# Masks of the second attention pass: zeros selected by GpSimd instead of masked products on TensorE

## The chip, the cores and the metric

One core of a Trainium2 chip runs the whole program. The metric is the device time of one launch in microseconds (us), the median of several runs. PE is TensorE, PEld its weight loads, DVE VectorE, ACT ScalarE, POOL GpSimd, SP the queue that issues most transfers.

## What is computed

Two layers over 2048 tokens (8 sequences of 256) of width 128. Each layer normalises its input, and adds attention and a mixture of experts of the same normalised rows:

```python
xn = _layernorm(x)
x = x + _L0_attn_ref(xn, ...) + _L0_ffn_ref(xn, ...)   # 16 heads of 8, window of 32 either side; 8 experts, top 2, Gelu
xn = _layernorm(x)
x = x + _L1_attn_ref(xn, ...) + _L1_ffn_ref(xn, ...)   # 8 heads of 128 through a latent of 32, causal; 8 experts, top 1, relu

# layer 0 attention (chunks of w = 32 queries against 96 keys)
valid = (y >= xq) & (y <= xq + 2 * w) & (kpos >= 0) & (kpos < s)
scores = jnp.where(valid[None, None], scores, -jnp.inf)
probs = jax.nn.softmax(scores, axis=-1)
# layer 1 attention
scores = jnp.where(causal, scores, jnp.finfo(scores.dtype).min)
probs = jax.nn.softmax(scores, axis=-1)
```

## The kernel before

The sequences are taken in four pairs (`it` 0 to 3); b is the sequence in a pair. Layer n = 0 and then n = 1 run over all four pairs. A pair does two things interleaved: the attention of pair `it`, and a share of the layer's expert tiles (128 rows each): none in pair 0, 15 in pairs 1 and 2, 9 in pair 3 for layer 0; none, 8, 8 and 7 for layer 1.

Attention works in units: two heads, so 8 units a sequence in layer 0 and 4 in layer 1. A first pass ("A") forms masked scores and takes the row maxima; these are turned and stored as two more rows of the operand stack `qst`. The second pass ("B", `scores`) forms the scores again, transposed and with the maximum subtracted by those rows, into one of two double banks of the PSUM tile `S`; ScalarE writes the exponentials (`exponentials`, L778 and L781) into `pt`; the context ("C", `context`) multiplies them with the values and with ones, for the sums, into the PSUM tile `M`; VectorE divides (`normalise`, L1518 and L1520) and TensorE applies the output weights ("OUT", `attn_out`, L935); VectorE adds to `base`.

Masks of both passes are products: before each score matmul one of identity and a mask of 0 and -1e30 (`band`, `low` or `up`, in `cb`) starts the accumulation. Every such product has line L829, the helper `acc_`.

The order is written out by `schedule`: a list of half steps, two to an expert tile step t. TensorE does w1(t), the first half step, the transposes of the hidden rows of t-1, w2(t-2), the second half step. ScalarE does the rows of t+1, Gelu of t, the first half step, the rounding copy of the hidden rows of t-1 (`round_hidden`, L766), the second half step. In pairs 0 and 3 of layer 0 the second pass stands alone: pair 0 has no tiles, and in pair 3 it follows the tile loop. GpSimd scatters rows: at the start of a layer 32 or 16 indirect transfers of rows to their experts (L633), then in each pair one per tile, the weighted result of the tile back to its tokens (L644). After layer 0's last pair it adds half of the scattered rows to `base` (L652, L654). Its queue is in order.

SP refills the stacks for the next pair (L510) once the last unit of a sequence has been scored (`b_done`), and after those issues it loads rows for expert tiles (L493).

The order of the second pass of layer 0:

```python
second = [[B(0, 0), B(0, 1)], [B(0, 2), B(0, 3)], [B(0, 4), B(0, 5)], [B(0, 6), B(0, 7)], [C(0, 0)],
          [B(1, 0), B(1, 1)], [OUT(0), B(1, 2), B(1, 3)], [B(1, 4), B(1, 5)], [B(1, 6), B(1, 7)], [C(1, 0)]]
```

Of the kernel before, what the change touches and what calls it, by code (L numbers as in the profile page):

```python
# [19 lines left out]
I32 = mybir.dt.int32  # L20
# [22 lines left out]
MADE = (2, 3)  # L43

# [36 lines left out]
CB, CB_ALL = columns(ident=P, band=2 * KW, low=P, up=P, before=P, ones=P)  # L81
# [3 lines left out]
def constants():  # L85
# [26 lines left out]
    b[:, CB["up"]:CB["up"] + P] = np.where(p[None, :] >= p[:, None], 0, NEG)  # L112
# [47 lines left out]
def schedule(n, it, tiles):  # L160

    nu = (8, 4)[n]
    B, C = (lambda b, u: ("B", (b, u))), (lambda b, c: ("C", (b, c)))
    MT, OUT = (lambda b: ("MT", b)), (lambda b: ("OUT", b))
# [24 lines left out]
    for i, x in enumerate(first):  # L189
        spread[i * m // len(first)].append(x)  # L190
    return head, spread + second + [[]] * tail


def build(nc, d, out):

    ctx = ExitStack()
    with ctx:
# [156 lines left out]
        def layer_sems(n):  # L354
            names = ("m_full m_free a_done max_done mneg_hi mneg_done b_done exp_done rden_done "
                     "xt_done x_t x_hi xsplit_done w1_done gelu_done at_done at_copied w2_done y_done scatter_go").split()
            l = Names()
            (l.m_full, l.m_free, l.a_done, l.max_done, l.mneg_hi, l.mneg_done, l.b_done,
# [245 lines left out]
        def _(pool):  # L604
# [20 lines left out]
            for n in range(2):  # L625
# [11 lines left out]
                def pair(it, tiles):  # L637
                    if not tiles:
                        return
                    for t in range(tiles):  # L640
                        k = t % NSLOT
                        pool.wait_ge(l.y_done, tile_count(n, it, t) + 1)
                        pool.sem_inc(l.scatter_go, 1)
                        pool.indirect_dma_start(ytok[n], bass.IndirectOffsetOnAxis(ap=xrow[:, k, P:P + 1].bitcast(I32), axis=0),  # L644
                                                ys[:, t % YSLOT, :], None).then_inc(l.row_back[k], 16)
# [13 lines left out]
        def _(act):  # L659
# [56 lines left out]
            for n in range(2):  # L716
# [13 lines left out]
                def pair(it, tiles):  # L730
# [37 lines left out]
                    def exponentials(b, u):  # L768

                        act.wait_ge(l.b_done, 2 * nu * it + nu * b + u + 1)  # L770
                        b2 = 2 * (u % 2)
# [36 lines left out]
                    else:  # L808
                        for t in range(tiles + 2):
# [5 lines left out]
                            if 1 <= t <= tiles:  # L815
                                round_hidden(t - 1)
# [7 lines left out]
        def _(pe):  # L824
# [94 lines left out]
            for n in range(2):  # L919
# [21 lines left out]
                def pair(it, tiles):  # L941
# [70 lines left out]
                    def scores(b, u):  # L1012

                        i = b * nu + u
                        if u == 0:
# [7 lines left out]
                        q0, b2 = b * SEQ, 2 * (u % 2)  # L1023
                        for t in range(2):
                            o = S[:, b2 + t, :]
                            if n == 0:
                                o = o[:, 0:2 * KW].rearrange("p (x q) -> p x q", x=2)
                                band = cb[:, CB["band"] + KW * t:CB["band"] + KW * (t + 1)].unsqueeze(1).broadcast_to([P, 2, KW])
                                acc_(o, identb, band, start=True)
                                x_ = acc_(o, kst[0:KROWS + 2, u // 2, q0 + t * P:q0 + (t + 1) * P],  # L1030
                                          qst[0:KROWS + 2, 2 * u:2 * u + 2, q0 + W0 * t:q0 + W0 * t + KW], stop=True)
                            else:
# [3 lines left out]
                                up = cb[:, CB["up"]:CB["up"] + P].unsqueeze(1).broadcast_to([P, 2, P])  # L1036
                                acc_(o[:, :, 0:P], identb, up, start=True)
                                x_ = acc_(o, kst[0:KROWS + 2, kv, q0 + t * P:q0 + (t + 1) * P],
                                          qst[0:KROWS + 2, 2 * u:2 * u + 2, q0 + t * P:q0 + SEQ], stop=True)
                        x_.then_inc(l.b_done, 1)  # L1040

                    def context(b, c):

                        o = use_m(f"C{b}{c}")
                        pe.wait_ge(l.exp_done, 2 * nu * it + nu * b + nu // NC[n] * (c + 1))
                        if n == 0:
                            for i in range(4):
# [15 lines left out]
                        x_.then_inc(l.m_full, 1)  # L1063
# [46 lines left out]
                    def attend(steps, p=it + 1):  # L1110
                        for kind, g in steps:
# [10 lines left out]
                            elif kind == "B":  # L1122
                                scores(*g)
                            elif kind == "C":
# [44 lines left out]
        def _(dve):  # L1169
# [262 lines left out]
            for n in range(2):  # L1432
# [18 lines left out]
                def pair(it, tiles):  # L1451
# [77 lines left out]

                    def gate(t):  # L1530
# [23 lines left out]
                    head, spread = schedule(n, place_of(it), tiles or T)  # L1554
                    spread = behind(spread)
# [65 lines left out]
```

## Time and profile before

| | |
|---|---|
| median of 3 runs | 568.54 us (566.27 to 570.76) |
| profiled execution, its own time | 571.09 us |
| profiled execution, span | 569.1 us |
| mean granted TensorE clock | 0.894 of full speed |
| TensorE, VectorE, ScalarE, GpSimd busy | 80%, 53%, 41%, 24% |

The span runs from the first to the last instruction of the execution. Busy time counts instructions that compute, not waits. A matmul's end is modelled, and matmuls are pipelined, so two that follow each other overlap in the timeline; the distance of their starts is the better measure. A row of the chain of waits gives its start, its length and what ran; the chain is followed back from the last instruction to whatever released each step.

### The profile page before, as it was taken

How to read it: one execution, taken by the hardware profiler on the slowest of the kernel's cores; microseconds unless marked ns; L12 is line 12 of the kernel's file. 1: busy time of each engine (PE TensorE's matmuls, PEld its weight loads, DVE VectorE, ACT ScalarE, POOL GpSimd, SP SyncE). 2: the span in 40 equal slices, each digit the busy share in tenths (PEclk: the TensorE clock that was granted, in tenths of full speed). 3: DMA queues.
4: the chain of work that ended last, by engine and by line, in shares of the span. 5: the costliest groups of instructions: out<-in, count | busy, mean ns of one | idle time of the engine just before them, and what ended most of it. 6: DMA issues, size and time to landing. Idle time of an engine off the chain costs nothing.

```text
span 569.1 us, 11780 instructions
## 1 busy us (share of the span) xinstructions
PE 456.1 (80%) x4063; PEld 362.8 (64%) x4094; DVE 300.8 (53%) x732; ACT 235.3 (41%) x412; POOL 134.8 (24%) x139
## 2 busy tenths in 40 slices
PE   1763987769998889989889886558689979988991
PEld 1452865548876668867768764446468768767761
DVE  6767881245522245512255529778456366356454
ACT  2422103335478444586454443512404613632530
POOL 8023776002221102221112231037001220220220
PEclk9965558989999979998999998956969998998997
DMA  7995797320133300132300080396830640470005
GB/s 243 205 120 158 212 147 173 64 44 25 41 106 75 77 16 27 38 106 75 81 10 27 24 225 2 98 231 184 225 69 22 185 105 6 128 160 11 17 16 152
DMA packets 74297, 55.90 MB, mean 98 GB/s; under 512 B 15085, under 2 KB 65656, under 8 KB 74248
## 3 DMA queue, kind: packets, MB, share of 16 engines
q1 hardware_dynamic: 70728, 47.95, 35.9%
q0 software_dynamic: 3520, 7.27, 4.2%
q8 instruction: 35, 0.57, 0.4%
q14 instruction: 14, 0.11, 0.1%
HBM read 32.98 MB, written 21.87 MB: 96 GB/s over the span
## 4 chain that ended last, share of the span: by engine, by line
PE 57%; DVE 16%; DMA 8%; ACT 7%; issue 6%; SPq 4%; POOL 1%; ACTq 0%; DVEq 0%; POOLq 0%
PE S L829 18%; PE XY L829 8%; PE M L829 8%; PE AT L1096 4%; SPq L510 3%; ACT pt L778 3%; PE HB L1084 2%; PE HB L1085 2%; PE HB L1088 2%; DVE mx L1492 2%; DMA tr<-xbuf 2%; DMA ytr<-ytok 2%; DVE vm L1518 2%; PE S L833 1%; PE XY L1076 1%
## 5 line engine op out<-in xcount | busy, mean ns | idle before, releaser
L644 POOL DMA_INDIRECT ytok<-tr x62 | 59.5, 960 | 330.7 <-DVE tr L1535 327.5
L829 PE MATMUL S<-cb 128*128 128x320 bf16 (+2 forms) x448 | 111.8, 303 | 22.0 <-ACT pt L778 6.9
L829 PE MATMUL S<-kst,qst 96*128 96x160 f32 (+2 forms) x384 | 88.1, 350 | 0.0
L829 PEld LDWEIGHTS S<-cb 128*128 128x128 bf16 x448 | 39.4, 106 | 52.9 <-issue 15.8
L829 PEld LDWEIGHTS S<-kst,qst 96*128 96x128 f32 x384 | 68.6, 235 | 3.7
L829 PE MATMUL XY<-wt,ah 128*128 x496 | 66.5, 277 | 1.6 <-ACT ah L766 1.6
L829 PE MATMUL S<-qst,kst 98*128 98x320 f32 (+1 forms) x192 | 65.2, 427 | 0.0
L829 PEld LDWEIGHTS XY<-wt,ah 128*128 128x128 f32 x496 | 60.2, 192 | 3.5 <-issue 3.4
L829 PE MATMUL M<-pt,vm 128*32 128x160 f32 (+2 forms) x768 | 48.2, 320 | 14.7 <-DVE cn L1520 6.6
L1492 DVE TENSOR_REDUCE mx<-S 128x4 f32<-128x640 f32 x64 | 52.6, 823 | 12.0 <-PE S L829 11.7
L1535 DVE TENSOR_SCALAR tr<-XY,tr 128x128 f32<-128x128 f32 x62 | 21.7, 350 | 63.7 <-PE XY L829 63.3
L778 ACT ACTIVATE pt<-S 128x640 f32<-128x640 f32 x64 | 42.0, 708 | 25.0 <-PE S L829 24.9
L749 ACT ACTIVATE tr<-XY,gbt 128x128 f32<-128x128 f32 x39 | 17.9, 458 | 76.7 <-PE XY L1076 76.7
L829 PE MATMUL M<-pt,ones 128*32 128x160 f32 (+2 forms) x768 | 47.8, 317 | 0.0
L766 ACT ACTIVATE ah<-AT 128x512 f32<-128x512 f32 x62 | 37.1, 598 | 21.3 <-PE AT L1096 21.1
L633 POOL DMA_INDIRECT xbuf<-tr,sl x32 | 33.6, 1050 | 37.7 <-DVE tr L1369 28.3
L760 ACT ACTIVATE tr<-HB 128x512 f32<-128x512 f32 x62 | 36.6, 590 | 13.5 <-remote 9.9
L829 PEld LDWEIGHTS S<-qst,kst 98*128 98x128 f32 x192 | 39.4, 205 | 0.9
L829 PEld LDWEIGHTS M<-pt,vm 128*32 128x32 f32 x768 | 24.2, 113 | 23.2 <-DVE cn L1520 7.8
L1518 DVE RECIPROCAL vm<-M 128x256 f32<-128x256 f32 x16 | 28.1, 1758 | 20.5 <-PE M L829 20.5
L1096 PE MATMUL AT<-cf,tr 128*128 128x128 f32 x248 | 37.5, 273 | 0.1
L1528 DVE TENSOR_TENSOR trr<-tr,trr 128x128 fp32r<-128x128 f32 x39 | 11.4, 292 | 47.9 <-ACT trr L754 47.9
(242 smaller groups left out, 768.4 us busy)
## 6 DMA issues: line engine op xcount, KB each, us to landing
qst<-qd SPq DMA_DIRECT2D x24, 256.0 KB
tr<-xbuf SPq DMA_DIRECT2D x62, 65.0 KB, 2.5
kst<-kd SPq DMA_DIRECT2D x24, 128.0 KB
qst<-qd SPq DMA_DIRECT2D x96, 32.0 KB
ytr<-ytok SPq DMA_DIRECT2D x12, 256.0 KB, 4.7
xbuf<-trr SPq DMA_DIRECT2D x1, 2496.0 KB, 17.6
raw<-in_L_ffn_W SPq DMA_DIRECT2D x8, 256.0 KB, 4.5
wt<-in_L_ffn_W SPq DMA_DIRECT2D x8, 256.0 KB
```

Source lines behind the costliest of these rows:

```text
L510: sp.dma_start(f32(to), of).then_inc(s.stacked[b], 16)
L633: pool.indirect_dma_start(xbuf[n], bass.IndirectOffsetOnAxis(ap=sl[:, k, t:t + 1], axis=0), xs[n][k][:, t, :], None).then_inc(l.row_back[t ...
L644: pool.indirect_dma_start(ytok[n], bass.IndirectOffsetOnAxis(ap=xrow[:, k, P:P + 1].bitcast(I32), axis=0), ys[:, t % YSLOT, :], None).then ...
L749: act.activation(tx[:, 0, :], XT, ACT.Identity, scale=gbt[:, 0, bass.ds(tile, 1)], bias=gbt[:, 1, bass.ds(tile, 1)]).then_inc(l.x_t, 1)
L760: act.activation(a[:, t % 2, :], HB[:], func).then_inc(l.gelu_done, 1)
L766: act.activation(ah[:, t % 2, :], AT[:], ACT.Copy).then_inc(l.at_copied, 1)
L778: act.activation(pt[:, 2 * u * 2 * KW:2 * (u + 1) * 2 * KW].rearrange("p (t k) -> p t k", t=2), S[:, b2:b2 + 2, 0:2 * KW], ACT.Exp, scale= ...
L829: return mm_(o, w, x, start=start, stop=stop, skip_group_check=True)
L1096: x_ = nc.tensor.transpose(AT[:, c * P:(c + 1) * P], a[:, t % 2, c * P:(c + 1) * P], ident)
L1492: V.tensor_reduce(mx[:, b, 2 * u:2 * u + 2, :].rearrange("p x t -> p t x"), S[:, b2:b2 + 2, 0:2 * KW].rearrange("p t (x k) -> p t x k", x= ...
L1518: V.reciprocal(rden[n][:, 0:SEQ], src[:, SEQ:2 * SEQ]).then_inc(l.rden_done, 1)
L1535: V.tensor_scalar(ys[:, t % YSLOT, :], YP, weight, None, ALU.mult).then_inc(l.y_done, 1)
```

## The change

1. Second pass, both layers: `scores` issues no mask products; the score matmul starts the accumulation itself. The constant `up` goes.
2. GpSimd gets `mask(b, j)`: after the exponential of a unit it writes zeros where the mask forbids. In layer 0 these are two selects of 2 x 2 x 128 elements a partition, the second after a wait for the first, since their columns overlap; in layer 1 two of 2 x 128 without a wait between. Contexts wait for `masked` in place of `exp_done`.
3. In GpSimd's queue a tile's scatter stands two steps later in its loop, between the masks of the step's two half steps. In layer 0's pair 3 all masks follow the tile loop, and the adds to `base` follow the masks.
4. Layer 0 takes its units in the order 0, 2, 4, 6, 1, 3, 5, 7, and the context in two halves: "CA" after the sixth unit (it needs the first four), the rest one half step after the eighth. The output product moves to the third half step of the next sequence.
5. In tile steps of layer 0 that hold exponentials (four in pair 1, four in pair 2) VectorE makes the rounding copy of the hidden rows, not ScalarE.

```diff
+UNITS = ((0, 2, 4, 6, 1, 3, 5, 7), (0, 1, 2, 3))
...
-        second = [[B(0, 0), B(0, 1)], [B(0, 2), B(0, 3)], [B(0, 4), B(0, 5)], [B(0, 6), B(0, 7)], [C(0, 0)],
-                  [B(1, 0), B(1, 1)], [OUT(0), B(1, 2), B(1, 3)], [B(1, 4), B(1, 5)], [B(1, 6), B(1, 7)], [C(1, 0)]]
+        second = [[B(0, 0), B(0, 1)], [B(0, 2), B(0, 3)], [B(0, 4), B(0, 5), CA(0)], [B(0, 6), B(0, 7)],
+                  [B(1, 0), B(1, 1), C(0, 0)], [B(1, 2), B(1, 3)], [B(1, 4), B(1, 5), OUT(0)], [B(1, 6), B(1, 7), CA(1)], [], [C(1, 0)]]
...
                 def pair(it, tiles):
+                    def mask(b, j):
+                        i = 2 * NU[n] * it + NU[n] * b + j
+                        u = UNITS[n][j]
+                        pool.wait_ge(l.exp_done, i + 1)
+                        pool.sem_inc(l.mask_go, 1)
+                        if n == 0:
+                            old, new = pt0[:, u, :, :, 0:P], pt0[:, u, :, :, WIN:KW]
+                            pool.affine_select(old, old, [[-WIN, 2], [0, 2], [1, P]], ALU.is_ge, 0.0, base=WIN,
+                                               channel_multiplier=-1).then_inc(l.half_masked, 1)
+                            pool.wait_ge(l.half_masked, i + 1)
+                            pool.sem_inc(l.mask_go, 1)
+                            pool.affine_select(new, new, [[WIN, 2], [0, 2], [-1, P]], ALU.is_ge, 0.0, base=0,
+                                               channel_multiplier=1).then_inc(l.masked, 1)
+                        else:
+                            for kt in range(2):
+                                d_ = pt1[:, u, 2 * SEQ * kt:2 * SEQ * kt + 2 * (SEQ - kt * P)].rearrange("p (x q) -> p x q", x=2)[:, :, 0:P]
+                                x_ = pool.affine_select(d_, d_, [[0, 2], [1, P]], ALU.is_ge, 0.0, base=0, channel_multiplier=-1)
+                            x_.then_inc(l.masked, 1)
...
-                    for t in range(tiles):
-                        k = t % NSLOT
-                        pool.wait_ge(l.y_done, tile_count(n, it, t) + 1)
...
+                    for t in range(tiles + 2):
+                        attend(spread[2 * t])
+                        if t >= 2:
+                            k = (t - 2) % NSLOT
+                            pool.wait_ge(l.y_done, tile_count(n, it, t - 2) + 1)
+                            pool.sem_inc(l.scatter_go, 1)
+                            pool.indirect_dma_start(...)
+                        attend(spread[2 * t + 1])
+                    for x in spread[2 * (tiles + 2):]:
+                        attend(x)
...
-                                acc_(o, identb, band, start=True)
                                 x_ = acc_(o, kst[0:KROWS + 2, u // 2, q0 + t * P:q0 + (t + 1) * P],
-                                          qst[0:KROWS + 2, 2 * u:2 * u + 2, q0 + W0 * t:q0 + W0 * t + KW], stop=True)
+                                          qst[0:KROWS + 2, 2 * u:2 * u + 2, q0 + W0 * t:q0 + W0 * t + KW], start=True, stop=True)
...
-                    def context(b, c):
-                        o = use_m(f"C{b}{c}")
-                        pe.wait_ge(l.exp_done, 2 * nu * it + nu * b + nu // NC[n] * (c + 1))
+                    def context(b, c, half=1):
+                        o = M[:] if n == 0 and half else use_m(f"C{b}{c}")
+                        pe.wait_ge(l.masked, 2 * nu * it + nu * b + (nu // NC[n] * (c + 1) if half else nu // 2))
                         if n == 0:
-                            for i in range(4):
+                            for i in (2 * half, 2 * half + 1):
...
+                    def copy_hidden(t):
+                        dve.wait_ge(l.at_done, tile_count(n, it, t) + 1)
+                        dve.wait_ge(l.w2_done, buffer_count(n, it, t))
+                        V.tensor_copy(ah[:, t % 2, :], AT[:]).then_inc(l.at_copied, 1)
...
                             attend(spread[2 * t])
+                            if 1 <= t <= tiles and copies[t]:
+                                copy_hidden(t - 1)
                             if t >= 2:
                                 gate(t - 2)
```

## Rows read from the trace of the kernel before

**Rows 1.** The page: busy time by engine; chain that ended last, by engine.
```profile
PE 456.1 (80%) x4063; PEld 362.8 (64%) x4094; DVE 300.8 (53%) x732; ACT 235.3 (41%) x412; POOL 134.8 (24%) x139
...
PE 57%; DVE 16%; DMA 8%; ACT 7%; issue 6%; SPq 4%; POOL 1%; ACTq 0%; DVEq 0%; POOLq 0%
```

**Rows 2.** Chain of waits, pair 0's end (start us, us, what).
```profile
99.95 1.77 DVE cn L1518
101.74 0.44 DVE cn L1520
...
107.26 0.31 SPq L510
...
118.94 0.93 PE M L935 x4
```

**Rows 3.** Chain of waits, second pass of pair 1.
```profile
165.10 1.30 ACT pt L778 x2
...
191.92 4.53 PE M L829 x128
```

**Rows 4.** Chain of waits, end of pair 3.
```profile
325.54 3.48 DMA ytok<-tr
...
329.46 4.53 DMA ytr<-ytok
...
334.07 1.28 POOL base L652
...
339.33 0.70 DVE base L1422
...
346.17 6.27 PE M L829 x128
```

**Rows 5.** Timeline of POOL: last row scatter of layer 0, last tile scatter.
```profile
95.09 0.96 POOL L633 DMA_INDIRECT xbuf<-tr,sl  x1 [0.30 <-issue]
...
325.54 0.96 POOL L644 DMA_INDIRECT ytok<-tr  x1 [2.61 <-DVE tr L1535]
```

**Rows 6.** Stretches: length, busy us per engine, granted clock, DMA share, GB/s.
```profile
163.10:196.40 33.30, 29.82 (x402) 24.68 (x404) 5.14 (x11) 25.43 (x37) 5.33 (x6) 1.00 0.31 76
...
444.40:465.60 21.20, 19.32 (x227) 14.25 (x226) 9.13 (x14) 8.85 (x14) 4.27 (x5) 1.00 0.63 162
...
346.20:349.50 3.30, 3.30 (x56) 2.71 (x60) 3.13 (x7) 0.88 (x2) 2.50 (x2) 0.56 0.02 5
```

**Rows 7.** Groups by line and shape: count, busy us, mean ns, idle before.
```profile
L644 POOL DMA_INDIRECT ytok<-tr x62 | 59.5, 960 | 330.7 <-DVE tr L1535 327.5 <-issue 3.2
...
L652 POOL TENSOR_TENSOR base<-base,ytr 128x512 f32<-128x512 f32 x2 | 2.6, 1282 | 7.6 <-DMA ytr<-ytok 7.6
...
L607 POOL MEMSET cn<- 128x640 f32 x1 | 0.6, 622 | 0.0
...
L606 POOL MEMSET cn<- 128x128 f32 x1 | 0.2, 195 | 0.0
...
L778 ACT ACTIVATE pt<-S 128x640 f32<-128x640 f32 x64 | 42.0, 708 | 25.0 <-PE S L829 24.9
...
L766 ACT ACTIVATE ah<-AT 128x512 f32<-128x512 f32 x62 | 37.1, 598 | 21.3 <-PE AT L1096 21.1
...
L1465 DVE COPY vm<-S 128x512 f32<-128x512 f32 x4 | 2.7, 682 | 0.0
```

**Rows 8.** Timeline of PEld, first scores of pair 1's second pass.
```profile
163.15 0.10 PEld L829 LDWEIGHTS S<-cb 128*128 128x128 bf16 x1 [0.67 <-issue]
163.16 0.20 PEld L829 LDWEIGHTS S<-qst,kst 98*128 98x128 f32 x1
```

**Rows 9.** Timeline of PE, start of pair 3's last context.
```profile
346.17 0.48 PE L829 MATMUL M<-pt,vm 128*32 128x160 f32 x8 [3.19 <-DVE base L1449]
...
347.43 0.78 PE L829 MATMUL M<-pt,ones 128*32 128x160 f32 x8
347.97 0.78 PE L829 MATMUL M<-pt,vm 128*32 128x160 f32 x8
```

More of the change, by code:

```diff
@@ L80 @@
                      before128=E * E, slot0=1, expert=1)
-CB, CB_ALL = columns(ident=P, band=2 * KW, low=P, up=P, before=P, ones=P)
+CB, CB_ALL = columns(ident=P, band=2 * KW, low=P, before=P, ones=P)
 CI, CI_ALL = columns(dest0=NT, dest1=NT)
@@ L191, in schedule, with with_exponentials @@
     return head, spread + second + [[]] * tail
+def with_exponentials(n, spread, t):
+    return n == 0 and any(x[0] == "B" for steps in spread[2 * t:2 * t + 2] for x in steps)
 def build(nc, d, out):
@@ L354, in layer_sems @@
         def layer_sems(n):
-            names = ("m_full m_free a_done max_done mneg_hi mneg_done b_done exp_done rden_done "
+            names = ("masked half_masked mask_go m_full m_free a_done max_done mneg_hi mneg_done b_done exp_done rden_done "
                      "xt_done x_t x_hi xsplit_done w1_done gelu_done at_done at_copied w2_done y_done scatter_go").split()
             l = Names()
-            (l.m_full, l.m_free, l.a_done, l.max_done, l.mneg_hi, l.mneg_done, l.b_done,
+            (l.masked, l.half_masked, l.mask_go, l.m_full, l.m_free, l.a_done, l.max_done, l.mneg_hi, l.mneg_done, l.b_done,
              l.exp_done, l.rden_done, l.xt_done, l.x_t, l.x_hi, l.xsplit_done, l.w1_done,
@@ L638, in pair, with attend @@
+                    def attend(steps):
+                        for kind, g in steps:
+                            if kind == "B":
+                                mask(*g)
+                    head, spread = schedule(n, place_of(it), tiles or T)
                     if not tiles:
+                        for x in spread:
+                            attend(x)
                         return
-                    for t in range(tiles):
-                        k = t % NSLOT
-                        pool.wait_ge(l.y_done, tile_count(n, it, t) + 1)
-                        pool.sem_inc(l.scatter_go, 1)
-                        pool.indirect_dma_start(ytok[n], bass.IndirectOffsetOnAxis(ap=xrow[:, k, P:P + 1].bitcast(I32), axis=0),
-                                                ys[:, t % YSLOT, :], None).then_inc(l.row_back[k], 16)
+                    for t in range(tiles + 2):
[4 more added lines that the diff above has]
+                            pool.sem_inc(l.scatter_go, 1)
+                            pool.indirect_dma_start(ytok[n], bass.IndirectOffsetOnAxis(ap=xrow[:, k, P:P + 1].bitcast(I32), axis=0),
+                                                    ys[:, (t - 2) % YSLOT, :], None).then_inc(l.row_back[k], 16)
+                        attend(spread[2 * t + 1])
@@ L646, in _ @@
+                    for x in spread[2 * (tiles + 2):]:
+                        attend(x)
                 loop(pool, n, pair)
@@ L766, in round_hidden, with exponentials @@
                         act.activation(ah[:, t % 2, :], AT[:], ACT.Copy).then_inc(l.at_copied, 1)
-                    def exponentials(b, u):
-                        act.wait_ge(l.b_done, 2 * nu * it + nu * b + u + 1)
-                        b2 = 2 * (u % 2)
+                    def exponentials(b, j):
+                        act.wait_ge(l.b_done, 2 * nu * it + nu * b + j + 1)
+                        u, b2 = UNITS[n][j], 2 * (j % 2)
                         if n == 0:
@@ L814, in pair @@
                             attend(spread[2 * t])
-                            if 1 <= t <= tiles:
+                            if 1 <= t <= tiles and not with_exponentials(n, spread, t):
                                 round_hidden(t - 1)
@@ L1010, in turn_max, with scores @@
                         x_.then_inc(l.m_full, 1)
-                    def scores(b, u):
-                        i = b * nu + u
-                        if u == 0:
+                    def scores(b, j):
+                        i = b * nu + j
+                        u = UNITS[n][j]
+                        if j == 0:
                             pe.wait_ge(s.max_in[b], MAX_IN[n] + 16 * 2 * (it + 1))
@@ L1062, in context @@
                                                   pt1[:, 2 * c + i // 2, at:at + SEQ - kt * P], start=(kt == 0 and lo == 0), stop=(kt == 1))
-                        x_.then_inc(l.m_full, 1)
+                        if half:
+                            x_.then_inc(l.m_full, 1)
                     def weights_at(t):
@@ L1123, in attend @@
                                 scores(*g)
+                            elif kind == "CA":
+                                context(g, 0, 0)
                             elif kind == "C":
@@ L1554, in pair @@
                     head, spread = schedule(n, place_of(it), tiles or T)
+                    copies = [with_exponentials(n, spread, t) for t in range(tiles + 2)]
                     spread = behind(spread)
```

10 lines of the change are left out of this document (3 added, 7 removed).

## The prediction

> **What bounds the kernel now.** I read the page's busy shares first, to see who is full, then the chain of waits stage by stage, then GpSimd's own timeline, then the table of stretches. Over the whole span TensorE is busy 80% and GpSimd 24%, and the chain that ended last is 57% TensorE [rows 1]. These averages hide what matters here, because the change loads GpSimd in four places only: the second attention pass of layer 0 in pairs 0 to 3.
>
> In pair 0 (no expert tiles) the chain ends the pass with the last score unit: the queue of SP starts to refill the stacks at 107.26, then loads rows, and the output product of pair 0 comes at 118.94 [rows 2]. In pair 1 the pass runs from the first exponentials at 165.10 to the end of the last context at 191.92 + 4.53 = 196.45 [rows 3]. ScalarE is busy 25.4 us of these 33.3, TensorE 29.8, GpSimd only 5.3 [rows 6]. Pair 2 looks the same. In pair 3 the chain leaves attention altogether: the last scatter lands, the scattered rows are loaded back, **GpSimd adds them to base from 334.07**, and only then come VectorE's adds and statistics and at 346.17 the last context [rows 4]. So in pair 3 GpSimd's queue is itself on the path.
>
> GpSimd's queue is in order. It issues the last layer-0 row scatter at 95.09 for 0.96, so it is free at 96.05, when pair 0's exponentials of batch half 0 are nearly all done; in pair 3 it is free at 325.54 + 0.96 = 326.50 [rows 5].
>
> **The price of a mask.** No select stands in the trace. Each layer-0 unit gets two selects of 512 elements, and the second waits for the first. Below: a fill writes 640 elements in 622 ns and 128 in 195 [rows 7], so 0.83 ns an element and 0.52 us for 512. Above: an add of 512 elements, which reads two operands and writes one, takes 1.28 us [rows 7]. A select reads one and writes one, and compares, so neither row is nearer; I take the middle, 0.90. With 0.15 for the unit's two waits (my allowance) a unit costs m = 2 x 0.90 + 0.15 = 1.95 us, with ends 1.19 and 2.71. ScalarE makes a unit's exponential in 0.71 [rows 7], so outside the expert steps GpSimd is the slower one even at the low end.
>
> The Trainium skill (GPSIMD Engine Reference, section Elementwise — side-by-side cycle accounting) gives 769 ns for a tight loop over 512 elements without data-dependent branching; by it m would be 1.69 and the sum below about +41. No run here shows that loop.
>
> **What a late mask holds up.** A context used to wait for exponentials, now for `masked`. CA, the first half context, stands after unit 5 in TensorE's order, so the units 6 and 7, the hidden transposes and the second expert product queue behind its wait; after CA, unit 6 must be scored and exponentiated before its mask. A half context is 64 matmuls: 4.53 / 2 = 2.27 at the full clock [rows 3, 6]. After 3.19 us of idle TensorE ran the last context of pair 3 at a granted clock of 0.56, the lower level (1.2 GHz) for most of that stretch, with groups of eight 0.54 apart [rows 6, 9]; 64 matmuls then take 8 x 0.54 = 4.3. The waits here are longer than that idle, so I use 4.3. A score unit has two weight loads of 0.20 left [rows 8], doubled about 0.7 at the lower level (estimate), an exponential 0.71, handovers 0.1: from CA's release to unit 6's mask 5.8 us.
>
> **Pair 0.** GpSimd starts at 96.05. Four masks: 96.05 + 7.80 = 103.85. Unit 6 is ready at 103.85 + 5.8 = 109.65, later than six masks (107.75). Ten masks remain: 109.65 + 19.5 = 129.15. Then the second half context 4.3, reciprocal and product 1.77 + 0.44 [rows 2]: 135.7. The output product that stood at 118.94 waits for it: **+16.7**. At m = 1.19 the same steps end masks at 118.5, and the refill of the stacks decides instead: context 0 ends at about 111.3, six units and the output product follow by 115.5 against 107.26, +8. At 2.71: +27.
>
> **Pairs 1 and 2.** GpSimd starts when the first unit is exponentiated, about 165.8. Sixteen masks 31.2, four scatters of 0.96 in between [rows 7] 4.0 with their waits, and about 1.4 of waiting for exponentials behind ScalarE's table loads (estimate): 202.4, the half context 4.3: 206.7 against 196.45, **+10.2 each**. At m = 1.19 GpSimd needs 24 us in a pass of 31 and keeps up; TensorE still queues behind CA: about +1. At 2.71: +22.
>
> The eight copies that leave ScalarE cost it 0.60 each and VectorE 0.68 [rows 7]: 4 x 0.60 = 2.4 a pair off an engine that has 25.4 of 33.3 to do [rows 6]. The masks cost TensorE a weight load of 0.10 each [rows 8], 32 a pair, 3.2. Both are worth nothing while GpSimd ends last, and are priced in the cheap rival. VectorE is busy 5.1 of 33.3 there [rows 6], which hides the copies; without that cover they would cost 0.68 each. Units 4 and 6, exponentiated earlier, wait for the store of the next keys and queries, which is issued before the pass begins: nothing.
>
> **Pair 3.** Masks start at 326.50 behind the last scatter: 326.50 + 7.8 + 5.8 = 340.1 for unit 6, + 19.5 = 359.6 for the last. GpSimd's adds to base stand behind all sixteen in its queue: 359.6 against 334.07, **+25.5**, and VectorE's adds, statistics and the last context follow one to one [rows 4]. Its half contexts both come after that, as before. At m = 1.19: +15. At 2.71: +36.
>
> **Layer 1.** 64 products go, each at least a load of 0.10 [rows 8]: 6.4, of which pair 0's quarter waits for exponentials anyway. I take **-4** (ends 0 and -6.4). Its 16 selects of 256 elements a pass, at half the price some 7 us, fit beside GpSimd's 4.3 of 21.2 [rows 6]; if a context still caught one, it would cost one select, half a microsecond.
>
> **Sum.** 16.7 + 2 x 10.2 + 25.5 - 4 = +58.6. The profiled execution spans 569.1 and took 571.1, 2.6 above the median of 568.5, inside the runs' own spread. Against the median: 568.5 + 58.6 = **627 us**. Low end: 8 + 2 + 15 - 4 = +21, 589. High end: 27 + 44 + 36 - 4 = +103, 672.
>
> **The rivals.**
>
> *A one-input operation streams at line rate.* Then a select costs what the fill does, 0.52 to 0.6, and the two pairs with expert tiles hide it; only the queue in front of pair 0 and pair 3's adds cost: +21, 589 us. For it speak the fill rows, against it that a select compares each element. The Trainium skill (GPSIMD Engine Reference, section Engine selection) says that GpSimd is about half as fast as VectorE with two inputs and roughly at line rate with one; the two-input part agrees here, 1.28 against 0.69 to 0.70 for VectorE's adds in [rows 4].
>
> *Not slower: masks hide behind exponentials everywhere.* That needs m under ScalarE's 0.71, a select of at most 0.28. Place and price: pairs 1 and 2 gain the copies 2.4 and half of the 3.2, 4 each; layer 1 gains 4; pair 0 still waits for 96.05 + 4 x 0.7, about +4, and pair 3's adds for the last exponential, about +8. Sum 0, 568 us. The fill, which reads nothing, already takes 0.52, which speaks against it.
>
> *The select costs more than a two-input add*, say 2.0. Then m = 4.15, GpSimd alone sets all four passes: pair 0 +50, pairs 1 and 2 +45 each, pair 3 +59, layer 1 -4: +195, 764 us. Nothing in the rows speaks for it; nothing excludes it.
>
> **How the numbers follow.** Forecast (select 0.6 to 1.28) 0.60; line rate 0.20; dearer than an add 0.10; hidden 0.10. The range takes the first two, 588 to 673, and leaves out 0.20. About 1% is what a measurement of this kernel can tell from no change. Of the hidden case 0.06 lies within 1% and 0.04 is faster by more; all else is slower: 0.90.
>
> **What the changed profile would show.** A select of 512 elements at 0.90 (128 of them), GpSimd's busy time up from 134.8 by some 115 + 29 us; GpSimd masks without gaps in pair 3, then its adds to base about 25 us after where they stood relative to the last scatter; waits of TensorE's contexts for GpSimd, the longest in pair 0; lower clock after them; 256 mask products instead of 448, 8 copies on VectorE and 54 on ScalarE. I am wrong if a select is near 0.3, if contexts wait for ScalarE and not for GpSimd, or if the adds to base are not the chain's step in pair 3.

## The result, and the profile after

| | before | after |
|---|---|---|
| median | 568.6 us (566.3 to 570.8) | 607.0 us (603.7 to 611.5) |
| profiled execution: time, span | 571.1, 569.1 us | 603.7, 601.8 us |
| mean granted TensorE clock | 0.894 | 0.859 |

The changed kernel takes 1.068 of the time before (95% interval 1.058 to 1.078): it is slower, by 38.4 us. The forecast of 627 lay 20 us above, and the range, 588 to 673, holds the time. Some executions of a kernel fall into a slower state, and ratios leave these out; in e5 below that left two of four runs, so it has no ratio.

The page after, busy time by engine and the chain that ended last by engine:

```profile
PE 448.0 (74%) x3901; PEld 354.2 (59%) x3902; DVE 308.0 (51%) x740; ACT 230.6 (38%) x404; POOL 237.2 (39%) x331
...
PE 53%; DVE 16%; POOL 11%; issue 7%; ACT 5%; DMA 4%; SPq 3%; POOLq 0%; DVEq 0%; ACTq 0%
```

Against [rows 1] GpSimd's busy time rose by 102.4 us, and its share of the chain from 1% to 11%. TensorE lost 8.1 us of busy time, at a lower mean clock.

The groups of GpSimd by line (count, busy us, mean ns, idle before):

```profile
L655 POOL TENSOR_SCALAR_AFFINE_SELECT pt<-pt 128x512 f32<-128x512 f32 x64 | 40.8, 637 | 10.8 <-POOL pt L651 10.8
L651 POOL TENSOR_SCALAR_AFFINE_SELECT pt<-pt 128x512 f32<-128x512 f32 x64 | 40.6, 635 | 21.8 <-ACT pt L816 21.6
...
L660 POOL TENSOR_SCALAR_AFFINE_SELECT pt<-pt 128x256 f32<-128x256 f32 x64 | 23.6, 406 | 14.2 <-ACT pt L819 14.2
```

A select of 512 elements takes 0.635 us. The 10.8 us in front of the second ones are about 0.17 for each, its wait for the first. So one unit's mask, from start to start, is 1.40 us.

**Pair 0.** First masks and gaps on GpSimd's timeline, then the waiting contexts on TensorE's:

```profile
93.89 0.66 POOL L651 TENSOR_SCALAR_AFFINE_SELECT pt<-pt 128x512 f32<-128x512 f32 x1
...
105.90 0.64 POOL L651 TENSOR_SCALAR_AFFINE_SELECT pt<-pt 128x512 f32<-128x512 f32 x1 [3.60 <-ACT pt L816]
...
114.01 0.64 POOL L651 TENSOR_SCALAR_AFFINE_SELECT pt<-pt 128x512 f32<-128x512 f32 x1 [2.49 <-ACT pt L816]
...
121.77 0.64 POOL L655 TENSOR_SCALAR_AFFINE_SELECT pt<-pt 128x512 f32<-128x512 f32 x1 [0.16 <-POOL pt L651]
```

```profile
99.67 0.76 PE L867 MATMUL M<-pt,vm 128*32 128x160 f32 x8 [7.33 <-POOL pt L655]
...
108.78 0.76 PE L867 MATMUL M<-pt,vm 128*32 128x160 f32 x8 [1.84 <-POOL pt L655]
...
122.46 0.76 PE L867 MATMUL M<-pt,vm 128*32 128x160 f32 x8 [3.10 <-POOL pt L655]
```

The wait goes round in a ring. TensorE stands 7.33 us in front of the first half context, for masks. Units 6 and 7 stand behind it, so GpSimd then runs out of exponentials for 3.60 us. The second half context at 108.78 holds the next sequence's units in the same way, and GpSimd stands for another 2.49. The output product, at 118.94 before [rows 2], comes at 128.63. VectorE's division moved by more, 112.7 to 126.4. The difference is a wait that was there before: TensorE stood 4.68 us behind pair 0's last context for the rows of an expert tile. Behind the late masks it no longer does. First before, then after:

```profile
117.34 0.30 PE L1076 MATMUL XY<-cf,tr 128*128 128x128 f32 x1 [4.68 <-DMA tr<-xbuf]
```

```profile
126.21 0.33 PE L1112 MATMUL XY<-cf,tr 128*128 128x128 f32 x1
...
128.63 0.71 PE L973 MATMUL M<-wo,cn 128*128 128x128 f32 x4 [1.41 <-DVE cn L1558]
```

**Pair 1**, TensorE and then GpSimd in the second pass:

```profile
183.17 0.53 PE L867 MATMUL M<-pt,vm 128*32 128x160 f32 x8 [4.31 <-POOL pt L655]
...
188.57 0.83 PE L867 MATMUL S<-qst,kst 98*128 98x320 f32 x4
...
193.83 0.76 PE L867 MATMUL M<-pt,vm 128*32 128x160 f32 x8 [2.71 <-POOL pt L655]
...
212.01 0.48 PE L867 MATMUL M<-pt,vm 128*32 128x160 f32 x8 [2.01 <-POOL pt L655]
```

```profile
176.18 0.63 POOL L651 TENSOR_SCALAR_AFFINE_SELECT pt<-pt 128x512 f32<-128x512 f32 x1 [2.35 <-ACT pt L816]
...
189.94 0.97 POOL L679 DMA_INDIRECT ytok<-tr  x1 [4.13 <-ACT pt L816]
...
195.22 0.64 POOL L651 TENSOR_SCALAR_AFFINE_SELECT pt<-pt 128x512 f32<-128x512 f32 x1 [1.45 <-ACT pt L816]
...
200.63 0.97 POOL L679 DMA_INDIRECT ytok<-tr  x1 [2.58 <-ACT pt L816]
...
205.11 0.64 POOL L651 TENSOR_SCALAR_AFFINE_SELECT pt<-pt 128x512 f32<-128x512 f32 x1 [0.64 <-ACT pt L816]
...
211.32 0.64 POOL L655 TENSOR_SCALAR_AFFINE_SELECT pt<-pt 128x512 f32<-128x512 f32 x1 [0.16 <-POOL pt L651]
```

TensorE waits for GpSimd three times. After its first wait the 64 matmuls of a half context have starts 0.53 apart for groups of eight, as in [rows 9], and the next score unit (188.57) comes only behind them. GpSimd has gaps of its own, all for ScalarE.

The passes of pairs 1 and 2, from the first exponential to the last division, as stretches: first before, then after (length, then PE, PEld, DVE, ACT and POOL busy, granted clock):

```profile
165.10:196.47 31.37, 27.95 (x389) 23.08 (x391) 4.85 (x10) 23.46 (x34) 4.80 (x5) 1.00 0.29 66
248.77:281.70 32.93, 29.50 (x390) 23.46 (x391) 4.85 (x11) 23.57 (x34) 4.80 (x5) 0.95 0.24 65
```

```profile
175.31:214.46 39.15, 28.32 (x359) 22.88 (x358) 7.24 (x14) 21.84 (x30) 24.87 (x37) 0.91 0.21 59
263.56:302.75 39.19, 28.34 (x358) 22.80 (x357) 7.19 (x15) 21.83 (x30) 24.87 (x37) 0.91 0.23 57
```

**Pair 3**, GpSimd's timeline, and the chain behind it:

```profile
346.70 0.96 POOL L679 DMA_INDIRECT ytok<-tr  x1 [2.61 <-ACT pt L816]
...
359.20 0.64 POOL L651 TENSOR_SCALAR_AFFINE_SELECT pt<-pt 128x512 f32<-128x512 f32 x1 [3.12 <-ACT pt L816]
...
368.32 0.64 POOL L651 TENSOR_SCALAR_AFFINE_SELECT pt<-pt 128x512 f32<-128x512 f32 x1 [3.50 <-ACT pt L816]
...
377.00 1.25 POOL L690 TENSOR_TENSOR base<-base,ytr 128x512 f32<-128x512 f32 x1
```

```profile
382.18 0.70 DVE base L1460
...
395.23 1.68 DVE cn L1556
```

The adds to `base` come 29.3 us after the end of the last scatter (347.66). Before, they came 7.6 after it [rows 4, 5]. VectorE's adds, statistics and the division follow in the chain, as before.

### The profile page after: what moved, and what is told of

Same layout as the page of the kernel before. It is cut to its first block, busy times and chain, and to the rows that moved or that the text cites. A ratio compares the mean times of both kernels' runs of the same rounds, so it can differ in the third digit from the quotient of the medians.

```text
span 601.8 us, 11811 instructions
## 1 busy us (share of the span) xinstructions
PE 448.0 (74%) x3901; PEld 354.2 (59%) x3902; DVE 308.0 (51%) x740; ACT 230.6 (38%) x404; POOL 237.2 (39%) x331
## 4 chain that ended last, share of the span: by engine, by line
PE 53%; DVE 16%; POOL 11%; issue 7%; ACT 5%; DMA 4%; SPq 3%; POOLq 0%; DVEq 0%; ACTq 0%
PE S L867 14%; PE M L867 11%; PE XY L867 8%; POOL pt L651 5%; PE AT L1132 4%; POOL pt L655 3%; DVE vm L1556 3%; PE HB L1120 3%; PE HB L1121 2%; PE HB L1124 2%; PE HB L1125 2%; ACT pt L816 2%; SPq L515 2%; DMA qd<-trr 1%; DVE cn L1556 1%
## 5 line engine op out<-in xcount | busy, mean ns | idle before, releaser
L867 PE MATMUL M<-pt,vm 128*32 128x160 f32 (+2 forms) x768 | 57.3, 374 | 65.0 <-POOL pt L655 37.0
L867 PE MATMUL S<-kst,qst 96*128 96x160 f32 (+2 forms) x384 | 85.2, 342 | 0.0
L867 PEld LDWEIGHTS M<-pt,vm 128*32 128x32 f32 x768 | 27.2, 131 | 78.0 <-issue 23.5
L867 PE MATMUL S<-cb 128*128 128x320 bf16 (+1 forms) x256 | 53.3, 295 | 8.7 <-DVE vm L1523 5.7
L867 PE MATMUL S<-qst,kst 98*128 98x320 f32 (+1 forms) x192 | 50.2, 375 | 11.4 <-ACT pt L816 5.8
L867 PE MATMUL M<-pt,ones 128*32 128x160 f32 (+2 forms) x768 | 56.4, 369 | 0.0
L651 POOL TENSOR_SCALAR_AFFINE_SELECT pt<-pt 128x512 f32<-128x512 f32 x64 | 40.6, 635 | 21.8 <-ACT pt L816 21.6
L638 POOL DMA_INDIRECT xbuf<-tr,sl x32 | 33.0, 1031 | 38.4 <-DVE tr L1407 28.9
L787 ACT ACTIVATE tr<-XY,gbt 128x128 f32<-128x128 f32 x39 | 17.8, 457 | 74.6 <-PE XY L1112 74.6
L867 PEld LDWEIGHTS S<-qst,kst 98*128 98x128 f32 x192 | 31.4, 202 | 25.0 <-issue 10.8
L1556 DVE RECIPROCAL cn<-M 128x256 f32<-128x256 f32 x8 | 14.0, 1754 | 61.6 <-PE M L867 61.6
L655 POOL TENSOR_SCALAR_AFFINE_SELECT pt<-pt 128x512 f32<-128x512 f32 x64 | 40.8, 637 | 10.8 <-POOL pt L651 10.8
L1578 DVE TENSOR_SCALAR tr<-XY,tr 128x128 f32<-128x128 f32 x62 | 21.7, 350 | 39.3 <-PE XY L867 38.9
L798 ACT ACTIVATE tr<-HB 128x512 f32<-128x512 f32 x62 | 36.6, 590 | 11.5 <-PE HB L1125 11.4
L804 ACT ACTIVATE ah<-AT 128x512 f32<-128x512 f32 x54 | 32.4, 601 | 18.8 <-PE AT L1132 18.7
```

Of the source, the lines that this page charges most:

```text
L638: pool.indirect_dma_start(xbuf[n], bass.IndirectOffsetOnAxis(ap=sl[:, k, t:t + 1], axis=0), xs[n][k][:, t, :], None).then_inc(l.row_back[t ...
L651: pool.affine_select(old, old, [[-WIN, 2], [0, 2], [1, P]], ALU.is_ge, 0.0, base=WIN, channel_multiplier=-1).then_inc(l.half_masked, 1)
L655: pool.affine_select(new, new, [[WIN, 2], [0, 2], [-1, P]], ALU.is_ge, 0.0, base=0, channel_multiplier=1).then_inc(l.masked, 1)
L798: act.activation(a[:, t % 2, :], HB[:], func).then_inc(l.gelu_done, 1)
L804: act.activation(ah[:, t % 2, :], AT[:], ACT.Copy).then_inc(l.at_copied, 1)
L867: return mm_(o, w, x, start=start, stop=stop, skip_group_check=True)
```

## The experiments

All kernels are edits of the changed kernel; a diff shows what is edited. The table splits each profiled execution by the start of VectorE's last division in each pair of layer 0; "layer 1" is the rest of the span. Ratios are to the kernel before, measured beside it, which took 567.7 with e1 to e4, 565.6 with e5 to e8 and 565.3 with e9 to e12; the last column is the median.

| | pair 0 | pair 1 | pair 2 | pair 3 | layer 1 | ratio (95%) | us |
|---|---|---|---|---|---|---|---|
| before | 112.7 | 83.8 | 85.2 | 70.8 | 216.6 | 1 | 568.6 |
| after | 126.4 | 88.1 | 88.3 | 92.4 | 206.7 | 1.068 (1.058 to 1.078) | 607.0 |
| e1 small selects | 116.1 | 82.8 | 78.6 | 82.2 | 212.0 | 1.006 (1.003 to 1.010) | 570.0 |
| e2 adds on VectorE | 128.9 | 87.8 | 88.9 | 84.4 | 211.2 | 1.060 (1.054 to 1.066) | 601.0 |
| e3 products in pairs 0, 3 | 110.1 | 91.2 | 91.9 | 73.1 | 208.9 | 1.016 (1.009 to 1.023) | 577.0 |
| e4 layer 1 only | 113.4 | 84.4 | 81.4 | 71.1 | 207.1 | 0.990 (0.986 to 0.994) | 563.2 |
| e5 e4 and copies | 115.6 | 82.9 | 81.4 | 70.9 | 210.6 | | 563.6 |
| e7 old order | 132.4 | 95.6 | 95.6 | 96.0 | 210.6 | 1.115 (1.110 to 1.120) | 631.3 |
| e8 no masks in layer 0 | 116.5 | 83.8 | 82.7 | 72.1 | 208.9 | 1.000 (0.996 to 1.004) | 566.3 |
| e9 half after units | 122.7 | 85.6 | 82.8 | 87.4 | 211.0 | 1.047 (1.041 to 1.054) | 592.6 |
| e10 order, no copies | 109.5 | 81.2 | 79.4 | 72.1 | 208.8 | 0.977 (0.972 to 0.983) | 553.1 |
| e11 half later, products | 110.9 | 85.7 | 85.0 | 71.3 | 206.8 | 0.988 (0.982 to 0.993) | 560.3 |
| e12 order and copies | 110.7 | 81.5 | 79.2 | 72.1 | 209.1 | 0.976 (0.970 to 0.982) | 554.2 |

The kernel of e12 also ran earlier, under the name e6 (555.2 us, ratio 0.978, 0.971 to 0.985). A stage of the same code differs between executions: layer 0 of e4 is that of before, and its pair 2 took 81.4, not 85.2. So differences of a few us are taken from the ratios.

**e1: the selects' length taken away.**

```diff
-    old, new = pt0[:, u, :, :, 0:P], pt0[:, u, :, :, WIN:KW]
+    old, new = pt0[:, u, :, :, 0:1], pt0[:, u, :, :, WIN:WIN + 1]
     pool.affine_select(old, old, [[-WIN, 2], [0, 2], [1, 1]], ...)   # and so for the others, layer 1 too
```

> As the changed kernel, but every select covers one column of each of its blocks instead of 128 (so most masked probabilities stay: that part of the computation is left out); every wait, every order and the place of the adds are kept. Theory (the length of the selects on GpSimd paces layer 0): a unit falls from about 1.39 us to some 0.5, so the masks hide behind the exponentials. What is left of the loss is the start of pair 0 behind GpSimd's row scatters (about +4) and pair 3's adds to base behind the last mask (about +8), less about 10 that layer 1 gains: 571 us, 563 to 580. Rival (the order in halves, the extra waits and the handovers to GpSimd cost the time, not the length): 595 or more.

Measured: 570.0, where the theory said 571. So the length of the selects makes most of the loss, not all of it. The changed kernel lies 52 us above the same kernel without layer 0's selects (e12 below; 1.0681 less 0.9761, by 568.6). Short selects take 35 of them away (1.0681 less 1.0064), and 17 stay: pair 0 takes 116.1 against 110.7 and pair 3 82.2 against 72.1, where the masks still start late and the adds still stand behind them. That the time is near that of the kernel before comes from gains of the order and of layer 1, which e4 and e10 measure. The mean granted clock of the profiled execution was 0.861, beside 0.859 for the changed kernel, so a lower mean clock alone does not make the loss. Its group on GpSimd also gives the select's fixed cost:

```profile
L651 POOL TENSOR_SCALAR_AFFINE_SELECT pt<-pt 128x4 f32<-128x4 f32 x64 | 13.6, 213 | 37.3 <-ACT pt L816 36.3 <-issue 0.6
```

(635 - 213) / 508 is 0.83 ns an element, the same slope as the fills of [rows 7].

**e2: the adds to base given to VectorE.**

```diff
-    # GpSimd, after layer 0: two adds for each of two quarters (L690, L692)
+    # VectorE, ahead of its own adds:
+    add_rows(0)
+    add_rows(1)
```

> As the changed kernel, but the four adds of scattered rows to base after layer 0, which stand behind pair 3's sixteen masks in GpSimd's queue, are made by VectorE, 0.70 us each in place of 1.28. Theory (in pair 3 the adds behind the masks set the end): 5.1 us of adds leave the path and 2.8 come in beside the masks, and the statistics that follow overlap the last masks, so some 8 to 16 us of the loss go: 595 us, 590 to 600. Rival (the last context, which waits for the last mask itself, is what ends pair 3, the adds only stand near it): within 3 us of the changed kernel's 607.

Measured: 601.0, a gain of 6 us by the medians, between the two expectations; the intervals of the two ratios overlap, so the size of the gain is loose. In the traces pair 3 fell from 92.4 to 84.4. In VectorE's order the adds stand behind the division of pair 3's first sequence, so they began only at 371.52, beside the last masks; and there the two engines slowed each other. VectorE's adds, and GpSimd's selects at the same time:

```profile
371.52 8.08 DVE L1453 TENSOR_TENSOR base<-base,ytr 128x512 f32<-128x512 f32 x8
```

```profile
371.87 0.88 POOL L655 TENSOR_SCALAR_AFFINE_SELECT pt<-pt 128x512 f32<-128x512 f32 x1 [0.17 <-POOL pt L651]
372.71 1.08 POOL L651 TENSOR_SCALAR_AFFINE_SELECT pt<-pt 128x512 f32<-128x512 f32 x1
...
380.87 0.63 POOL L651 TENSOR_SCALAR_AFFINE_SELECT pt<-pt 128x512 f32<-128x512 f32 x1
```

Eight adds took 8.08, 1.01 each, against 0.70 in [rows 4]; selects beside them took 0.88 to 1.08, and 0.63 again once the adds were done. The last mask ended at 382.3 and the last context began at 383.58, so the masks would soon have been the limit in any case.

**e3: products kept in pairs 0 and 3.**

```diff
+    if n == 0 and tiles != STEP_TILES[0]:            # pairs 0 and 3
+        acc_(o, identb, band, start=True)
...
-    pe.wait_ge(l.masked, ...)
+    pe.wait_ge(l.exp_done if n == 0 and tiles != STEP_TILES[0] else l.masked, ...)
```

> As the changed kernel, but pairs 0 and 3 of layer 0 (the two without expert tiles beside the second pass) keep the mask products and their contexts wait for exponentials again; pairs 1 and 2 and layer 1 have the selects; order in halves and copies stay. Theory (GpSimd paces where nothing hides it): the +13.8 of pair 0 and the +21.8 of pair 3 go, the 3 to 4 of each of pairs 1 and 2 stay, layer 1 gives back about 10: 568 us, 561 to 575. Rival (the new order of units, half contexts or VectorE's copies cost it): 585 or more.

Measured: 577.0, 2 us above the theory's range and well under the rival's. Pairs 0 and 3 went back to 110.1 and 73.1, as expected. But pairs 1 and 2 cost more than I read off the traces of before and after: against e12, which has products there and the same order, 9.7 and 12.7. The passes of e3 are as long as those of the changed kernel, 38.9 and 39.3 beside 39.15 and 39.19. What differs is the stretch in front of them, which hid part of the loss in the changed kernel: 52.3 us here from pair 0's last division to pair 1's first exponential, and 52.4 before, but 49.0 in the changed kernel, where TensorE no longer waits for rows. The pass of pair 1 in stretches, first e3, then e12 (length, then PE, PEld, DVE, ACT and POOL busy, granted clock):

```profile
162.30:201.20 38.90, 27.91 (x357) 22.13 (x358) 7.43 (x14) 21.92 (x31) 24.88 (x37) 0.91 0.21 59
```

```profile
163.20:192.20 29.00, 28.23 (x392) 22.64 (x391) 7.48 (x14) 22.02 (x31) 4.79 (x5) 1.00 0.28 72
```

TensorE and ScalarE are busy for as long in these 38.9 us as in 29.0 without selects. GpSimd is busy for 24.9 of the 38.9, so it is not full either: the three engines take turns.

**e4: selects in layer 1 alone.**

```diff
-    if kind == "B":
+    if kind == "B" and n == 1:
         mask(*g)
...
+    if n == 0: acc_(o, identb, band, start=True)     # and the old order, whole contexts, copies on ScalarE
```

> Layer 0 entirely as before (products, old order, whole contexts, copies on ScalarE); selects only in layer 1. Theory (layer 1's gain is its own: 64 products go, and TensorE stays at full clock into the next pair): about 10 us faster than before, 558, 555 to 562. Rival 1 (the gain seen in layer 1 is only time that a later layer 0 gives back, waits that are hidden once more): 565 or more. Rival 2 (the recorded term, -4): 562 to 566.

Measured: a ratio of 0.990 (0.986 to 0.994), that is 5.5 us (3.2 to 7.8). That is near the recorded term, not the 10 that the two traces seemed to show. Layer 1 with the same selects (all rows after "before" but e1) spreads from 206.7 to 211.2 over the executions of the table, so a difference of two traces does not carry 10.

**e5: copies on VectorE beside that.**

```diff
+    return n == 0 and any(x[0] == "B" for ...)       # with_exponentials, as in the change; else as e4
```

> Layer 0 with products, old order and whole contexts as before, selects only in layer 1, and beside that the eight rounding copies on VectorE. Against the kernel with selects in layer 1 alone (563.2). Theory (the copies were ScalarE's, which is busy 25.4 of 33.3 us in the pass, but TensorE's scores pace it more, so at most half of 2 x 2.4 comes out): 561, 558 to 564. Rival (VectorE's copies delay its own statistics and divisions): 565 or more.

Measured: 563.6 beside 565.6 for before, at the end of the theory's range, and no gain or loss against e4 that so few runs could show. The better test of the copies is e10 beside e12.

**e6 and e12: the whole change but layer 0's selects.**

```diff
-    if kind == "B":
+    if kind == "B" and n == 1:
         mask(*g)
...
+    if n == 0: acc_(o, identb, band, start=True)     # order, half contexts and copies of the change stay
```

> Everything of the change but the selects of layer 0: new order, half contexts, copies on VectorE, products in layer 0; selects in layer 1. Against the same with selects in pairs 1 and 2 (577.0) it tells what these selects cost. Theory (the selects, not the order, lengthen pairs 1 and 2 by about 7 each): 562, 557 to 567. Rival (the order in halves or the copies make pairs 1 and 2 longer): 572 or more.

> Everything of the change but layer 0's selects (new order, half contexts, copies on VectorE, products in layer 0; selects in layer 1), once more beside the two above, as their measure and as the version that beats both kernels: 555, 553 to 558, ratio to before 0.971 to 0.985. Rival (its first timing, four runs, was a low draw): ratio 0.987 or more.

Measured: 555.2 and 554.2. It is faster than the theory's range, 557 to 567: order and half contexts are a gain of their own, 7 to 8 us against e4. It is the version that beats both kernels, 0.976 (0.970 to 0.982) of before.

**e7: selects with the old order and whole contexts.** The units go in plain order and the context is one again.

```diff
-    second = [... [B(0, 4), B(0, 5), CA(0)], [B(0, 6), B(0, 7)], [B(1, 0), B(1, 1), C(0, 0)], ...]
+    second = [... [B(0, 4), B(0, 5)], [B(0, 6), B(0, 7)], [C(0, 0)], [B(1, 0), B(1, 1)], ...]
```

> The whole change without its fourth part: selects in both layers, copies on VectorE, but the units in the old order, whole contexts in their old place. Theory (the half context lets TensorE work during the masks of the other half, and costs a stall of its own before units 6 and 7; the whole context in front of the next sequence's units makes them wait for eight masks): about 2 us a pair worse than the changed kernel, 615, 607 to 622. Rival (the half context in front of units 6 and 7 is the expensive part of the change): 600 or less.

Measured: 631.3, 24 us worse than the changed kernel, more than the theory's 8. The direction is the theory's, the size is not. TensorE in pair 0 stands for all eight masks, and the next sequence behind it:

```profile
106.69 0.76 PE L867 MATMUL M<-pt,vm 128*32 128x160 f32 x8 [12.27 <-POOL pt L655]
...
125.49 0.76 PE L867 MATMUL M<-pt,vm 128*32 128x160 f32 x8 [5.47 <-POOL pt L655]
```

So within the change the order and the half contexts together save a good part of what the selects cost: 24 us here, where without selects they are worth 7 (e10 less e4 below).

**e8: layer 0's second pass without masks.**

```diff
-    acc_(o, identb, band, start=True)                # and no mask() for n == 0
```

> Layer 0's second pass with no mask at all, neither product nor select (that part of the computation is left out), old order and copies on ScalarE; layer 1 with selects. It tells the most that taking the products away from TensorE could ever bring in layer 0, against selects in layer 1 alone (563.2). Theory of the prediction (a product costs its weight load, 0.10, and half of it counts): 4 x 1.6 us, 557, 553 to 560. Rival (a product costs TensorE its whole matmul of about 0.30 us, 9.6 a pair, and most of it counts): 545 or less.

Measured: 566.3, no faster than with the products (e4, 563.2). Neither expectation holds. The passes of pairs 1 and 2 as stretches from the first exponential to the last division, e4 and then e8:

```profile
164.88:197.76 32.88, 29.46 (x389) 23.70 (x391) 4.84 (x10) 23.66 (x34) 4.79 (x5) 0.95 0.25 65
247.82:279.19 31.37, 27.93 (x390) 23.13 (x391) 4.85 (x10) 23.43 (x34) 4.79 (x5) 1.00 0.23 69
```

```profile
166.14:200.25 34.11, 28.22 (x358) 22.26 (x359) 4.85 (x10) 23.62 (x34) 4.79 (x5) 0.90 0.28 67
249.30:282.90 33.60, 27.71 (x357) 22.58 (x359) 4.85 (x11) 23.66 (x34) 4.79 (x5) 0.90 0.26 66
```

TensorE has 32 matmuls fewer to do in a pass, and yet the passes are 1.2 and 2.2 us longer. Its waits for exponentials rose from 2.6 us in a pass to 4.4 and 4.5, the granted clock of the pass is 0.90 in place of 0.95 and 1.00, and in pair 1 the first sequence's context, the same 128 matmuls, takes 5.69 us in place of 4.48. So in this order no select, however cheap, could have won anything by taking these products away; in the new order e1, with its short selects, shows pairs 1 and 2 at 82.8 and 78.6 against 81.5 and 79.2 with products, no gain either.

**e9: the first half context behind units 6 and 7.**

```diff
-    [B(0, 4), B(0, 5), CA(0)], [B(0, 6), B(0, 7)],
+    [B(0, 4), B(0, 5)], [B(0, 6), B(0, 7), CA(0)],
```

> The changed kernel, but the first half context of the first sequence (CA of b = 0) stands after the units 6 and 7 in TensorE's order, not before them. Theory (in front of them it holds their scores back behind four masks, and GpSimd then runs dry until unit 6 is exponentiated: about 3.6 us idle in pair 0, 3.1 in pair 3): 2 to 3.6 us a pair come back, 596, 591 to 601. Rival (GpSimd's work alone ends the passes, or the stall only moves to the units behind the second half context): 604 or more.

Measured: 592.6, 14 us faster than the changed kernel by the medians and 12 by the ratios, in the theory's range. Every pair of layer 0 is shorter, by 2.5 to 5.5. The half context in front of two unmasked units was a stall of the change's own making.

**e10: order and half contexts without the copies.**

```diff
-    return n == 0 and any(x[0] == "B" for ...)
+    return False                                      # else as e12
```

> New order and half contexts with products in layer 0, copies left on ScalarE; selects in layer 1. Against the same with copies on VectorE, which runs beside it. Theory (the half contexts fill the time in which TensorE waited for exponentials and ScalarE for units behind a whole context; the copies alone brought nothing in the old order): within 3 us of it, 553 to 559. Rival (only both together help, since ScalarE paces the pass once the context is cut): 561 to 565.

Measured: 553.1 beside 554.2 for e12. The copies bring nothing that these runs can tell; the order and the half contexts bring the gain over e4.

**e11: e12 with the half context behind units 6 and 7.** (The edit of e9.)

> New order, half contexts and copies with products in layer 0, selects in layer 1, and the first half context after the units 6 and 7. Theory (with products the half context waits for exponentials only, which are done by then, so its place in front of units 6 and 7 costs nothing and fills TensorE while ScalarE works): the same as in front of them or up to 4 us slower, 555 to 559. Rival (its place costs here too): 552 or less.

Measured: 560.3, 6 us slower than e12, a little beyond the theory's 4. Pairs 1 and 2 lost 4.2 and 5.8. The same move that gains 12 to 14 us with selects costs 6 with products.

## Why the prediction was right, and where its size came from

The time lies in the range, but partly by luck: a price too high covered stalls that the working left out. The terms by their own marks in the two traces:

| part, and the prediction's mark before | predicted | in the traces |
|---|---|---|
| pair 0: output product, 118.94 | +16.7 | +9.7 (128.63) |
| pair 1: the pass, 31.4 | +10.2 | +7.8 (39.2) |
| pair 2: the pass, 32.9 (taken to be as pair 1) | +10.2 | +6.3 (39.2) |
| pair 3: end of the last scatter to the adds to `base`, 7.6 | +25.5 | +21.8 (29.3) |
| layer 1 | -4 | -9.9 (-5.5 by e4's ratio) |
| the stretches between | 0 | -3.0 (-3.2 of it between the passes of pairs 1 and 2: 52.3 before, 49.1 after) |
| sum | +58.6 | +32.7, spans 569.1 and 601.8 |

What the parts of the change are worth, by the ratios (1% of 568.6 is 5.7; a difference of two ratios carries some 4 to 7 us of uncertainty):

| part | us | from |
|---|---|---|
| selects in pairs 0 and 3 | +29.7 | after less e3: 1.0681 - 1.0158 |
| selects in pairs 1 and 2 | +22.6 | e3 less e12: 1.0158 - 0.9761 |
| order and half contexts, without selects | -7.4 | e10 less e4: 0.9773 - 0.9903 |
| copies on VectorE | -0.7, no difference | e12 less e10 |
| layer 1 | -5.5 | e4 |

These five add up to the result by construction, 38.7, since each starts where the next ends, so the agreement shows nothing. They also hold for this order of taking things away only: e7 shows that order and half contexts are worth far more with selects than without.

- **GpSimd in layer 0's four passes decides: right.** e1 and e6 show it from both sides. The two rivals that price it much higher or hide it, 764 and 568, are out.
- **The price of a select: the term that was mis-sized.** I took the middle, 0.90, and m = 1.95; measured are 0.635 and 1.40. The lower neighbour, the fill, was the better one, as the line-rate rival had it (0.52 to 0.6). With 1.40 the prediction's own working gives +9.0, +1.5, +1.5, +17.8 and -4: 594 us, 13 below what was measured. (With the 1.69 that it quotes the same working gives +43, not +41.) The Trainium skill (GPSIMD Engine Reference, section Elementwise — side-by-side cycle accounting) has 769 ns for a tight loop over 512 elements; here 635 were measured for a select, and the measurement decides. Its section Engine selection, roughly line rate with one input, agrees: VectorE copies 512 elements in 0.68 [rows 7].
- **The line-rate rival's consequence was wrong**, though its price was nearly right: it hid the masks of the pairs with expert tiles. They lengthen these passes by 10 us each, 28.9 in e12 to 38.9 and 39.3 in e3.
- **The hold-up behind the first half context: right in pairs 0 and 3.** 5.8 us were worked out from its release to unit 6's mask; in pair 0 it is 99.67 to 105.90, 6.2. With m = 1.40 the same working leaves GpSimd idle for 4 x 1.40 + 5.8 - 6 x 1.40 = 3.0; 3.60 and 3.12 were measured, and e9 shows what its place was worth.
- **The step that missed: the stall behind the second half context.** I let ten masks run without a gap after unit 6. Units of the next sequence stand behind that context too: 2.49 in pair 0, 3.50 in pair 3.
- **Pairs 1 and 2: a near number out of two errors.** Here I left both stalls out, though the same contexts stand in front of the same units. GpSimd's stretch came out almost as forecast, 35.8 us (176.18 to 211.96) for 36.6, but from other parts: I had 31.2 of masks and 1.4 of gaps; measured are 16 x 1.40 = 22.4, and gaps of 4.13, 1.45, 2.58 and 0.64, 8.8 in all. The price was 8.8 too high and the gaps 7.4 too low. The half context behind them took 2.45 (212.01 to 214.46) and not 4.3.
- **Pair 0 and pair 3: right in mechanism**, under 16.7 and 25.5 because of m. The adds to `base` behind the masks are in the chain; e2 shows that moving them gives back some 6 us of the loss, by an interval that overlaps.
- **Order and half contexts: missed.** I priced them only as a place where masks wait. Without selects they shorten the passes of pairs 1 and 2, 31.4 and 32.9 us before, to 28.9 in e12. There TensorE waits 0.8 us in pair 1's pass for exponentials, against 2.6 in e4: I read it so that the half context runs while ScalarE makes exponentials, and that the next units no longer stand behind a whole context.
- **Copies worth nothing, layer 1 about -4: right.** The cheap rival's 4 us a pair for pairs 1 and 2, from copies and products, was too much: e8 and e10 show nothing for either.

## What to carry to other kernels

A step that moves to a new engine is priced by its own time and by what stands behind the waiting instruction on each in-order engine; with a price too high and a stall missing the sum can come out right for the wrong reason. Where a half of a context should stand depends on who releases it: in front of the next units when it waits for work already done, behind them when it waits for a slow engine, and the same move was worth +6 us or -12 to -14. Work taken off the busiest engine need not bring anything: e8 gives that ceiling in one run, before anything is built to replace the work.

## What the runs showed of the hardware that was not expected

A select of n elements a partition took about 0.21 us and 0.83 ns an element (213 ns for 4, 406 for 256, 635 for 512).

VectorE's adds of two operands and GpSimd's selects slow each other when they run together: 0.70 to 1.01 and 0.64 to as much as 1.08 in e2. The Trainium skill (SBUF — State Buffer, section Who interferes with whom) says that a VectorE instruction with two inputs in SBUF contends with a GpSimd instruction that reads it; these rows agree that they contend. They show both engines slowed by about half: one add and one select took 1.04 us together, less than 0.70 + 0.64, so neither stood for the whole of the other's instruction.

Taking 32 matmuls out of a pass in which TensorE at times waits for ScalarE lowered the granted clock of the pass from 0.95 and 1.00 to 0.90 (e4 and e8), and the pass was longer, not shorter. That the lower clock alone used up the gain was not tested apart. The same pass of the same code, before and e4, took 31.4 us twice where 1.00 was granted and 32.9 twice where 0.95 was.
